# A selective scan at the head of a layer: GpSimd's small steps earlier in a unit, silu of z read out of PSUM, one more state by the spread B

## The diff under test

GpSimd's four split operations move from steps 3, 5, 11 and 13 to 2, 3, 4 and 5; its dt goes from step 7 to 6, its du from 9 to 7. The transposes bT and duT move from steps 12 and 13 to 10 and 11, and both halves of z to step 12. Silu of z is computed by ScalarE as it reads the two banks, in step 13, where before it copied them and ran silu in place afterwards. State 13 goes from the turned states to those of the spread B.

```diff
--- before.py
+++ after.py
@@ -55,7 +55,7 @@
 
 
 
-SPREAD = (0, 2, 4, 7, 8, 9, 15)
+SPREAD = (0, 2, 4, 7, 8, 9, 13, 15)
 
 
 def is_turned(s):
@@ -70,10 +70,10 @@
             ("conv", 1, 0), ("conv", 1, 1), ("z", 1, 0), ("z", 1, 1), ("bT", 0, 0), ("duT", 0, 0), ("duT", 0, 1)]
 PLAN = [("xp", 1, 0, [0, 0]), ("conv", 2, 0, [1, 1, 2, 2]), ("dt", 1, 0, [4]), ("dt", 1, 1, [5]),
         ("back", -1, 0, [6]), ("back", -1, 1, [6]), ("conv", 2, 1, [7, 7, 8, 8]), ("out", -1, 0, [9, 9]),
-        ("z", 2, 0, [10]), ("z", 2, 1, [11]), ("bT", 1, 0, [12]), ("duT", 1, 0, [12]), ("duT", 1, 1, [13])]
+        ("bT", 1, 0, [10]), ("duT", 1, 0, [10]), ("duT", 1, 1, [11]), ("z", 2, 0, [12]), ("z", 2, 1, [12])]
 SILU_STEP = 13
 SOFTPLUS_STEP = 6
-SPLIT_STEPS = (3, 5, 11, 13)
+SPLIT_STEPS = (2, 3, 4, 5)
 
 
 def bank_tasks(u):
@@ -735,7 +735,7 @@
                     act.wait_ge(sem("n0_out"), QUARTERS)
                 if v >= 3:
                     wait_left(act, "back", v - 3, h)
-                nc.scalar.activation(sz[v % 3][:, h, :], G, ACT.Copy).then_inc(left(task), 1)
+                nc.scalar.activation(sz[v % 3][:, h, :], G, ACT.Silu).then_inc(left(task), 1)
             elif kind == "conv":
                 if v == 1:
                     act.wait_ge(sem("n0_out"), 3)
@@ -767,11 +767,15 @@
                 nc.scalar.activation(yo[:, out_tiles(v), :], G.rearrange("p (t d) -> p t d", d=D), ACT.Copy).then_inc(
                     left(task), 1)
 
-        def act_silu(act, v, kind, t, done):
+        def act_silu(act, v):
+
             for h in range(HALVES):
-                wait_left(act, kind, v, h)
-            t2 = t[v % 3].rearrange("p h t -> p (h t)")
-            nc.scalar.activation(t2, t2, ACT.Silu).then_inc(sem(done), 1)
+                wait_left(act, "conv", v, h)
+            t = xc[v % 3].rearrange("p h t -> p (h t)")
+            nc.scalar.activation(t, t, ACT.Silu).then_inc(sem("m_silu"), 1)
+            for h in range(HALVES):
+                act_bank(act, ("z", v, h))
+            nc.scalar.preload_act_table_set("natural_log_exp_and_others")
 
         def seqs_of(ap):
             return ap.rearrange("p (b t) -> p b t", t=T)
@@ -827,7 +831,7 @@
             G = task_bank(number)
             if kind == "back":
                 dve.wait_ge(sem("m_g"), number + 1)
-                dve.wait_ge(sem("m_gate"), v + 1)
+                wait_left(dve, "z", v, h)
                 nc.vector.tensor_tensor(yg[:, h, :], G, sz[v % 3][:, h, :], ALU.mult).then_inc(left(task), 1)
             elif kind == "out" and v % 2:
                 yc = yo[:, out_tiles(v), :]
@@ -965,9 +969,9 @@
                         ALU.mult).then_inc(sem("m_hc"), 1)
                     if u + 1 < UNITS and k in SPLIT_STEPS:
                         pool_split(pool, u + 1, SPLIT_STEPS.index(k))
+                    if u + 1 < UNITS and k == 6:
+                        pool_dt(pool, u + 1)
                     if u + 1 < UNITS and k == 7:
-                        pool_dt(pool, u + 1)
-                    if u + 1 < UNITS and k == 9:
                         pool_du(pool, u + 1)
                     if u == UNITS - 1 and k in (8, 12):
                         add_beta((k - 8) // 4)
@@ -1036,15 +1040,11 @@
                 if task == ("bT", 0, 0):
                     for s in range(AHEAD):
                         act_decay(act, s)
-                    act_silu(act, 1, "conv", xc, "m_silu")
-                    act_silu(act, 1, "z", sz, "m_gate")
-                    nc.scalar.preload_act_table_set("natural_log_exp_and_others")
-                act_bank(act, task)
+                    act_silu(act, 1)
+                if task[0] != "z":
+                    act_bank(act, task)
                 if task == ("conv", 0, 1):
-                    act_silu(act, 0, "conv", xc, "m_silu")
-                if task == ("z", 0, 1):
-                    act_silu(act, 0, "z", sz, "m_gate")
-                    nc.scalar.preload_act_table_set("natural_log_exp_and_others")
+                    act_silu(act, 0)
                 if task == ("dt", 0, 1):
                     act_softplus(act, 0)
             for u in range(UNITS):
@@ -1057,14 +1057,12 @@
                         if is_turned(s + AHEAD):
                             act_scale(act, s + AHEAD)
                     for task, steps in bank_tasks(u):
-                        if steps[-1] == k:
+                        if steps[-1] == k and task[0] != "z":
                             act_bank(act, task)
                     if k == SOFTPLUS_STEP and u + 1 < UNITS:
                         act_softplus(act, u + 1)
                     if k == SILU_STEP and u + 2 < UNITS:
-                        act_silu(act, u + 2, "conv", xc, "m_silu")
-                        act_silu(act, u + 2, "z", sz, "m_gate")
-                        nc.scalar.preload_act_table_set("natural_log_exp_and_others")
+                        act_silu(act, u + 2)
             act_leave(act, UNITS - 1)
             for task, _ in bank_tasks(UNITS):
                 act_bank(act, task)
```

## What the kernel has to compute

```python
xz = x @ in_proj_w.T
xi, z = jnp.split(xz, 2, axis=-1)
xp = jnp.pad(xi, ((0, 0), (D_CONV - 1, 0), (0, 0)))
xc = conv_b + sum((xp[:, k:k + l, :] * conv_w[:, k] for k in range(D_CONV)))
xc = _silu(xc)
dbl = xc @ x_proj_w.T
dt = jax.nn.softplus(dbl[..., :DT_RANK] @ dt_proj_w.T + dt_proj_b)
Bm = dbl[..., DT_RANK:DT_RANK + D_STATE]
Cm = dbl[..., DT_RANK + D_STATE:]
dA = jnp.exp(dt[..., None] * A)
dBu = (dt * xc)[..., None] * Bm[:, :, None, :]

def step(h, inp):
    dA_t, dBu_t, C_t = inp
    h = dA_t * h + dBu_t
    return (h, jnp.einsum('bdn,bn->bd', h, C_t))
y = ys.transpose(1, 0, 2) + xc * D
y = y * _silu(z)
return y @ out_proj_w.T
```

## Baseline

| what | value |
|---|---|
| time, median of 3 (lowest, highest) | 1365.97 us (1363.49, 1366.84) |
| the profiled execution's own time; its span | 1368.14 us; 1366.3 us |
| busy over the span: PE, DVE, ACT, POOL | 1009.7, 1043.7, 904.1, 948.2 us |
| busy in the 103 us from 466 to 569 us, two units: PE, DVE, ACT, POOL | 92.26, 91.80, 96.78, 90.69 us |
| granted TensorE clock in that stretch | 0.97 of full speed |

### Profiler output for the unedited kernel

One profiled execution on the slowest core, in us unless ns is written; L12 is line 12 of the kernel. 1 busy time (PEld: TensorE's weight loads), 2 busy tenths in 40 slices (PEclk: granted clock), 3 DMA queues, 4 the chain that ended last, 5 costly groups with the idle time before them and its releaser, 6 DMA issues.

```text
span 1366.3 us, 17463 instructions
## 1 busy us (share of the span) xinstructions
PE 1009.7 (74%) x6154; PEld 774.5 (57%) x6154; DVE 1043.7 (76%) x1402; ACT 904.1 (66%) x1584; POOL 948.2 (69%) x511
## 2 busy tenths in 40 slices
PE   3588898898898898998988977736082554886562
PEld 1256676676666666766756766726082233575462
DVE  5098888898889989988979989988416999566511
ACT  0789999999989999999989898632032333423130
POOL 2288989989979889889879889866735233334633
PEclk9899999999999999999999999965586686898577
DMA  4722222223222222223232233430113000000114
GB/s 145 231 72 85 79 78 93 78 79 93 78 79 85 79 84 87 77 84 82 79 84 80 74 97 85 127 123 11 53 51 98 1 0 0 1 0 11 42 57 140
DMA packets 76566, 101.92 MB, mean 75 GB/s; under 512 B 7256, under 2 KB 40920, under 8 KB 76096
## 3 DMA queue, kind: packets, MB, share of 16 engines
q1 hardware_dynamic: 73408, 94.46, 23.5%
q0 software_dynamic: 3072, 6.36, 1.3%
HBM read 85.49 MB, written 15.30 MB: 74 GB/s over the span
## 4 chain that ended last, share of the span: by engine, by line
PE 38%; DVE 21%; ACT 20%; issue 9%; POOL 9%; DMA 2%; SPq 1%; POOLq 0%; DVEq 0%; ACTq 0%
PE PS L637 8%; ACT wo L795 6%; PE PS L614 6%; ACT work L811 6%; PE PS L673 4%; DVE r L1291 4%; DVE rows_out L552 3%; POOL dispatched L403 3%; POOL wi L962 2%; DVE stats L535 2%; PE PS L687 2%; PE PS L393 2%; PE PS L632 2%; DVE PS L1286 2%; PE PS L683 2%
## 5 line engine op out<-in xcount | busy, mean ns | idle before, releaser
L962 POOL TENSOR_TENSOR wi<-r,work 128x1024 f32<-128x1024 f32 x256 | 602.8, 2368 | 116.0 <-DVE r L1291 91.5
L1291 DVE TENSOR_TENSOR_SCAN r<-wo,PS 128x1024 f32<-128x1024 f32 x256 | 577.3, 2280 | 33.8 <-PE PS L614 26.3
L637 PEld LDWEIGHTS PS<-ident,wi 128*128 128x128 f32 x2048 | 245.5, 145 | 88.1 <-issue 76.7
L637 PE MATMUL PS<-ident,wi 128*128 128x128 f32 x2048 | 280.4, 282 | 3.6 <-POOL wi L962 3.6
L811 ACT ACTIVATE work<-work,bT 128x256 f32<-128x256 f32 x572 | 242.2, 496 | 0.0
L795 ACT ACTIVATE wo<-work,acols 128x510 f32<-128x510 f32 x256 | 168.1, 712 | 8.4 <-DVE r L1291 6.5
L614 PE MATMUL PS<-ident,work 128*128 128x128 f32 x1144 | 161.3, 287 | 13.6 <-DVE r L1291 11.5
L795 ACT ACTIVATE wo<-x,acols 128x510 f32<-128x510 f32 x256 | 167.8, 710 | 4.6 <-DVE r L1291 4.4
L614 PEld LDWEIGHTS PS<-ident,work 128*128 128x128 f32 x1144 | 138.0, 149 | 22.8 <-DVE r L1291 18.3
L620 PE MATMUL PS<-parts,sel 96*128 96x512 bf16 x226 | 72.0, 403 | 72.3 <-POOL parts L861 54.8
L673 PE MATMUL PS<-xT,w_misc 128*128 128x512 f32 x256 | 123.6, 609 | 2.2 <-ACT xT L572 1.7
(11 more groups left out here) (191 smaller groups left out, 1728.5 us busy)
## 6 DMA issues: line engine op xcount, KB each, us to landing
work<-c_rows SPq DMA_DIRECT2D x256, 256.0 KB, 3.2
x<-x_in SPq DMA_DIRECT2D x8, 512.0 KB, 5.3
combined<-wi SPq DMA_DIRECT2D x4, 1024.0 KB, 10.2
r<-combined SPq DMA_DIRECT2D x8, 512.0 KB, 6.2
dispatched<-wi SPq DMA_DIRECT2D x2, 1040.0 KB, 7.3
work<-dispatched SPq DMA_DIRECT2D x8, 260.0 KB, 4.2
wi<-wi_in SPq DMA_DIRECT2D x1, 2048.0 KB, 7.8
wo<-wo_in SPq DMA_DIRECT2D x1, 2048.0 KB, 13.0
```

Of the source, the lines that this page charges most:

```text
L637: last = nc.tensor.matmul(y4[:, i, h, :], hC[:, s % RING, UT * h + P * i:UT * h + P * i + P], ident[:], start=False, stop=(n == STATE - 1 ...
L962: nc.gpsimd.tensor_tensor(halves_of(hC[:, s % RING]), halves_of(hs[:, s % RING]), Cs[:, s % C_RING, :].rearrange("p (h t) -> p h t", h=1). ...
L1291: nc.vector.tensor_tensor_scan(hs[:, s % RING, way], dA[:, s % RING, way], flat(X[s % 2])[:, way], 0.0, ALU.mult, ALU.add).then_inc(sem("m ...
```

## Measured

The edit saved 1.7% of the run time.

The changed kernel takes 1341.44 us (median of 4, 1340.07 to 1344.02) against 1366.4 us (1363.49 to 1368.74) for the kernel before beside it: a ratio of 0.9826, 95% interval 0.98 to 0.9852. The profiled execution has a span of 1340.3 us against 1366.3.

The account below looks back on a forecast made before the run. Four engines were taken as nearly full, VectorE pacing the last steps and TensorE bounding steps 2 to 6. Terms of -2.6 - 0.4 + 1.2 us a unit gave 1339 us, eased to 1342, range 1325 to 1358.

Parts of the forecast that it names:

- The sum that led there: Per unit: -2.6 - 0.4 + 1.2 = -1.8 us, about 27 us over 15 units, or 1339 us.
- The step that failed: At a unit's start, ending TensorE's 3.72 us wait gains VectorE 1.35 us at once, about 2.6 us by step 5.
- TensorE's backlog: Steps 2 to 6, TensorE working back to back and late; claimed gone with the earlier split, within the 2.6 us.
- this relief of ScalarE: ScalarE loses four scalings for state 13, 1.7 us, and one silu of about 1.0 us; no term in the sum.
- VectorE's extra multiplication: One more multiplication for state 13 where VectorE sets the pace, claimed to cost 1.22 us a unit.
- The rival that I named: TensorE or ScalarE paces a unit's first half, so waits only move: 1380 us; slower was given 0.10.
- GpSimd's lighter late steps: Steps 12 and 13 hold only products with C; waits of about 0.8 us end in part, 0.4 us a unit.

## Review

### Why the time was right and the reason was wrong

**Outcome.** I forecast 1342 us, faster, and measured 1341.44 us against 1366.4: the direction and the size are right. The sum that led there was not.

**The step that failed** is the one that gave 2.6 us a unit to the earlier split. I had read that TensorE waits 3.72 us at a unit's start for GpSimd's last split, and that VectorE is late from there to step 5. Both are in the trace. But I took the end of that wait for the end of all waiting, and did not ask what TensorE needs next: the scaled input of state 1 from ScalarE. In the kernel before, ScalarE finished it 1.85 us after TensorE's wait had ended (530.84 + 1.69 = 532.53 us against 530.68), and the transposes of it began at 533.20. So they could come 0.67 us earlier at most. ScalarE's rows there:

```profile
524.99 1.28 ACT L774 ACT_TABLE_LOAD   x1
...
529.60 1.33 ACT L795 ACTIVATE wo<-work,acols 128x510 f32<-128x510 f32 x2
...
530.84 1.69 ACT L811 ACTIVATE work<-work,bT 128x256 f32<-128x256 f32 x4
```

With GpSimd's split, dt and du moved alone the kernel took 1377.6 us, 1.15% slower than before: TensorE then waited 4.6 us a unit for ScalarE, and the stretch at half clock behind the wait fell on work that VectorE needs. With the split alone put back to its late steps, the changed kernel took 1335.4 us: the gain is there without the early split. Nor did TensorE's backlog in steps 3 to 6 go, as the 2.6 us assume: VectorE's waits of 0.74, 0.93, 0.66 and 0.66 us there are in the changed kernel as in the kernel before.

**The main cause** is that ScalarE's queue at the end of a unit became shorter. Before the decay and scaling of the next unit's state 1 it had two table loads and two passes of silu, about 4.6 us in a row (from 524.99 to 529.60 us in the rows above), and this queue decides when TensorE and then VectorE can go on with state 1. Silu of z, computed while its banks are read, takes one pass of 1.06 us out of it. With that pass alone put back, and all else as changed, the kernel took 1364.1 us, the time of the kernel before (ratio 1.001, 0.9989 to 1.0031), and TensorE's wait for the scaling rose from 18.1 to 43.8 us over 14 units. A unit grew by 1.52 us, more than the 1.06 us of the pass; behind the longer wait TensorE was longer at half clock (mean granted clock from 116 to 840 us 0.95 against 0.97). I had this relief of ScalarE in one clause and gave it no term in the sum.

**State 13.** I counted VectorE's extra multiplication as a loss of 1.22 us a unit in a stretch where it sets the pace. Put back among the turned states it made the changed kernel slower by 9 to 11 us (1350.2 us; the ratio to the kernel before 0.9908 against 0.9826): its four scalings of 1.7 us together stood in the same queue of ScalarE, and TensorE's wait for the scaling of state 1 rose from 18.1 to 37.0 us. On the kernel before it alone changed nothing (1363.2 against 1363.7 us). TensorE there still waited for the split, 54.3 us in all, which fits, but no run shows that this is why.

**The rival that I named**, TensorE or ScalarE pacing the first half of a unit, was the right picture of where waits go. Its price of 1380 us doesn't follow from its own terms: 16 times 1.22 us on 1366 is 1385 us. That GpSimd's moves alone measured 1377.6 us is no proof of it, as that kernel has no extra multiplication. In the full change the rival did not come about, because the other two parts relieved ScalarE: with silu's pass put back the time was 1364.1 us, with state 13 put back 1350.2.

**Late steps.** I gave 0.4 us a unit to GpSimd's lighter late steps. VectorE's waits for GpSimd, 3.3 us in 724 in the kernel before, are gone in the changed kernel. That is 0.2 us a unit, and it isn't the split's: they are gone too where only state 13 was spread and GpSimd's steps stayed.

**The sum once more.** 1.8 us over 15 units was forecast, 27 us. Between first and last scan 20.3 us were measured, and 5.6 us ahead of the first scan, of which 1.3 us is a load that landed earlier. The rest of the 5.6 is not shown to be the change's. VectorE's waits fell by 2.4 us a unit, near the 3.0 that I gave to the split and the late steps together, but with the split put back late they fell by 3.0. So the agreement with 1342 is in good part luck: another part of the change brought about the sum that I had given to the split.

**Not settled.** The new places of dt, du, bT and duT were not run by themselves, so their shares are open, as is the price of silu's pass with the split late; together with the early split and state 13 they come to nothing once silu of z is apart.

### What to carry to other kernels

When an engine that runs in order waits for one thing, look up when its next operands are ready before the wait is priced: the gain from ending it is capped by the next producer, here at 0.67 us for the transposes of state 1. Price a change by the queue that ends last at that place and not by busy shares; a pass of 1.06 us on ScalarE, in a burst before a unit's start, was worth some 23 us over the units. Where idle time of TensorE can't be avoided, try to place it so that the work behind it is work for which nobody waits.

### What the runs showed of the hardware

- After 3.72 us without a matmul TensorE ran at a granted clock of 0.50 (1.2 of 2.4 GHz), and was back at 1.00 a few microseconds later. Behind the shorter waits of the other kernels it was so in some units only: behind 2.35 us in the kernel with the split late the clock was 0.50 in the unit looked at, and of the changed kernel's seven units behind about 2.59 us four had a stretch at half clock (52.0 us a unit) and three had none (50.3 to 50.5 us), so such a stretch cost 1.5 to 1.7 us. The kernel before, a stretch right behind its wait:

```profile
530.60:533.20 2.60, 2.52 (x11) 2.08 (x12) 1.43 (x2) 2.60 (x7) 2.60 (x2) 0.50 0.38 99
```

  Eight transposes took 1.92 us there and 1.04 later. The Trainium skill, in "TensorE: Matmul & The Clock Gate", Part 1, describes these two levels, slow after idle time; the stretch above agrees. What I had not expected is that the place of the wait seems to matter: with about the same wait one input earlier, units with a stretch at half clock took 50.7 us against 52.0, and the mean unit 49.83 against 50.55.
- A table load took 1283 ns on average, and the operation behind it began within 0.02 us of its end (533.41 + 1.28 against 534.70). The Trainium skill, in "ScalarE: Activation LUTs", section "What ACT_TABLE_LOAD costs", has 1283 ns for the load, which agrees, and about 1380 ns more for a drain. No such gap shows here: ScalarE's stretch from table load to scaling is closed, so in this kernel a switch costs 1.28 us.
- The time up to the first scan scatters by several microseconds between traces of the same prologue code (63.5, 63.5, 66.3 and 67.7 us).
